# A planner's costs, due times and assignment changed, and unread products placed on TensorE where the plan has it idle

## The chip, the cores and the metric

The kernel runs on one core of one Trainium2 chip. The metric is device time in microseconds, smaller is better. A core has TensorE (PE, matrix products, results in PSUM), VectorE (DVE), ScalarE (ACT), GpSimd (POOL) and SyncE (SP, here only for DMAs). Each engine works through its own list of instructions in order and waits on semaphores.

## What is computed

The input is 128 sequences of 125 frames with 128 features. One token per window of 8 frames is made (117 per sequence, 64 channels), and two layers follow. Cut to what matters:

```
h  = relu(sum_f,d window[f,d] * filt[f,d] * W[f,d,:] + b)        # 8 taps
n  = layernorm(h); a = exp(-softplus(delta(n)))
h += (C(n) * scan(a, (1-a) * B(n) * x(n))) @ Wy + by             # a recurrence over the tokens
n  = layernorm(h); gate = sigmoid(n @ proj.T + b) > 0.5          # 8 bits per token
h += (sign(n) @ sign(sum_e gate_e * W_e)) * scale                # a weight table per bit pattern
n  = layernorm(h)                                                # phases, sin and cos, causal sum
h += sum_k causal(cos_k*v)*cos_q + causal(sin_k*v)*sin_q, / norm
n  = layernorm(h); H = gelu(n @ W1 + b1); p = softmax(H @ Wg + bg)
h += p[best] * (H @ Wd[best] + bd[best])                         # best of 8 experts
```

## The kernel before

The 128 sequences are worked in 16 chunks of 8. A chunk goes through a **front** pass (taps, `conv`; norm 1; recurrence, `delta`, `x`, `b`, `c`, `scan`, `y`; norm 2; gate bits, `gates`, `code`, `alike`, `rank`) and later through a **back** pass (`gather`, `ysum`, `h3`, norm 3, phases and attention, norm 4, `up`, `logits`, `down0` to `down3`, `h5`, store).

Between the two stands a **sort**. All tokens of a group of 8 chunks are put in order of their 8-bit gate pattern, so that a block of 64 tokens shares one 64x64 table of signs. There are two groups. For each the offsets are worked out (`sums` to `block_gates`), 16 `table` steps build the tables, GpSimd scatters the signs of the tokens to DRAM with indirect DMAs (`scatter0`, `scatter1`, L1545, 8 DMAs a chunk), 12 strips are loaded, multiplied and stored (`load_strip` to `store_strip`), and GpSimd gathers the results (`gather0`, `gather1`, L1554, 8 a chunk). Back passes of group 0 can only start when its strips are stored, those of group 1 when theirs are.

**Who does what.** PE makes products and transposes; a job of PE takes one of four PSUM slots (two banks each), and another engine's job that reads the slot gives it back. A norm is: sum and centring on DVE (L1134, L1140), squares on ACT (L958), their sum on DVE (L1149), the power -0.5 on GpSimd (`norm1` to `norm4`, L1523, tiles rstd_a and rstd_b), and the scaling `xn1` to `xn4` (L626, tiles xn_a for norms 1 and 3, xn_b for 2 and 4). Scaling, `ysum` (L1559), `h5` (L1569), `hid_lo` (L1399) can be done by GpSimd or DVE. The transposes of norms are L706, the projections L717, the taps L729, the recurrence's output L753, the gates L760, the routing L905 and L911, the 24 products of each `down` job L922.

**What sets the order.** A planner runs when the kernel is built. The tables `FRONT`, `BACK`, `SORT`, `TABLE_STEP`, `SLOT_STEP` and `STRIP_STEP` hold for each job its engine, its assumed time, the time to landing of a DMA, a due time and what it follows. `all_jobs()` spreads them over chunks, with due times shifted by `FRONT_EACH`, `BACK_FROM`, `BACK_EACH` and `SORT_DUE`. `ELSEWHERE` says for which chunks a job of GpSimd is put on DVE, with another time and due time (through `moved()`). `planned()` then plays the jobs: of those that could begin earliest, the one with the smallest due time is next on its engine. The result is a fixed list per engine and a PSUM slot per PE job. Only these lists go into the kernel; the assumed times do not. Inside a PE job the wait for the slot (`wait_free`) comes first, then the waits for operands, then the products.

In the kernel before, `ELSEWHERE` puts `hid_lo0`, `hid_lo1`, `xn1` and `xn2` of all 16 chunks on DVE; `xn3`, `xn4`, `ysum` and `h5` are GpSimd's in all chunks.

Of the kernel before, what the change touches and what calls it, by code (L numbers as in the profile page):

```python
# [14 lines left out]
ACT = mybir.ActivationFunctionType  # L15
AX = mybir.AxisListType

P = 128
# [45 lines left out]
    ("SP load_x", 0.1, 3.0, 14.6, "", "ACT frames_hi 2, POOL frames_lo 2"),  # L64
    ("ACT frames_hi", 1.04, 0, 1071.1, "SP load_x", "PE conv 2"),
    ("POOL frames_lo", 2.41, 0, 186.6, "ACT frames_hi", ""),
    ("PE conv", 6.76, 0, 323.5, "POOL frames_lo", ""),
    ("ACT odd", 1.04, 0, 58.5, "PE conv", "DVE conv 1"),
    ("DVE conv", 1.35, 0, -621.5, "ACT odd", "PE turn 1"),
    ("PE turn", 0.7, 0, -45.8, "DVE conv", ""),  # L70
    ("ACT turn", 0.58, 0, -414.3, "PE turn", "DVE y 2"),
    ("DVE norm1", 1.59, 0, 216.0, "ACT turn", "POOL xn1 1"),
# [10 lines left out]
    ("ACT delta", 2.15, 0, 1098.2, "PE delta", "DVE scan 1"),  # L83
    ("PE b", 1.04, 0, -113.7, "DVE turn1", ""),
    ("DVE b", 1.2, 0, 853.1, "PE b, ACT x", ""),
    ("DVE scan", 3.51, 0, 271.6, "DVE b, ACT delta", "PE y 1"),
# [12 lines left out]
    ("ACT signs", 0.64, 0, -229.8, "POOL xn2", ""),  # L99
    ("PE gates", 1.32, 0, -507.4, "DVE turn2", ""),  # L100
    ("DVE gates", 1.51, 0, -302.2, "PE gates", ""),
    ("PE code", 0.73, 0, -60.2, "DVE gates", ""),
    ("ACT code", 0.55, 0, 1002.4, "PE code", ""),
    ("PE alike", 1.79, 0, 121.1, "ACT code", ""),
# [26 lines left out]
    ("DVE score", 1.14, 0, 206.6, "PE score", "PE attend 1"),
    ("PE attend", 2.32, 0, -99.2, "DVE score, ACT value", ""),
    ("DVE attend", 1.99, 0, -438.3, "PE attend", "DVE bias 2, POOL xn4 1"),
    ("ACT squares4", 0.64, 0, 610.4, "DVE attend", "DVE squared4 1"),
# [13 lines left out]
    ("ACT logits_t", 0.66, 0, -194.3, "PE logits_t", "PE logits 1"),  # L148
    ("PE logits", 1.27, 0, -488.9, "ACT logits_t", ""),
    ("DVE logits", 1.94, 0, -425.1, "PE logits", "DVE down3 1"),  # L150
    ("ACT zth", 0.27, 0, 343.8, "DVE logits", ""),
# [9 lines left out]
    ("PE turn_gate", 0.33, 0, 788.6, "DVE prob", ""),  # L161
    ("ACT turn_gate", 0.27, 0, 475.8, "PE turn_gate", "PE bias 1"),
    ("PE bias", 0.8, 0, -417.8, "ACT turn_gate", ""),
    ("DVE bias", 0.69, 0, 572.6, "PE bias", "POOL h5 1"),
    ("POOL h5", 1.31, 0, -457.8, "DVE bias, DVE down3", "SP store_out 2"),
    ("SP store_out", 0.1, 3.0, -338.8, "POOL h5", ""),
)
SORT = (
    ("DVE sums", 0.72, 0, 1828.0, "", ""),
    ("PE totals", 0.73, 0, 113.3, "DVE sums", ""),  # L170
    ("DVE totals", 1.12, 0, -115.5, "PE totals", ""),
    ("PE cross", 0.52, 0, -634.0, "DVE totals", ""),
    ("DVE cross", 4.19, 0, -739.1, "PE cross", ""),
    ("PE columns", 1.17, 0, -100.3, "DVE cross", ""),
    ("DVE columns", 1.06, 0, -516.8, "PE columns", ""),
    ("PE block_gates", 0.92, 0, -560.3, "DVE columns", ""),
    ("ACT block_gates", 0.5, 0, -172.6, "PE block_gates", ""),
)
# [4 lines left out]
SLOT_STEP = (
    ("PE slots", 0.73, 0, -403.6, "", ""),
    ("DVE slots", 1.34, 0, -105.8, "PE slots", ""),
    ("POOL scatter0", 5.21, 2.0, 14.4, "DVE slots", ""),
    ("POOL scatter1", 5.21, 2.0, 29.1, "POOL scatter0", ""),
)
STRIP_STEP = (
    ("SP load_strip", 0.2, 3.0, -443.8, "", "PE turn_strip 2"),  # L190
# [1503 lines left out]
```

## Time and profile before

| | |
|---|---|
| median of 3 runs | 920.32 us (915.29 to 921.23) |
| the profiled execution's own time | 918.41 us |
| its span, first to last instruction | 916.6 us |
| mean granted TensorE clock | 0.831 of full speed |
| busy: PE, DVE, ACT, POOL | 774.3, 631.9, 468.7, 500.6 us |
| products of PE | 5708 |
| longest group: `down` products, L922 | 105.3 + 102.1 + 101.9 us |
| indirect DMAs of GpSimd | 135.5 + 135.0 us busy |

Busy time of an engine is the union of its instructions. Products are pipelined, so a mean of about 400 ns for a product of 512 columns is longer than the distance from one start to the next. "Granted clock" is the share of 2.4 GHz that TensorE got; single stretches stand at 0.5 (1.2 GHz) or 1. "Issue" before an instruction is time in which nothing that the profile shows was waited for; ahead of an indirect DMA it is part of its price.

### The profile page before, as it was taken

Reading aid. Unit: us, or ns where it says so; the run is one execution under the profiler, and the core shown is the slowest. Engines: PE = TensorE matmul, PEld = TensorE weight load, DVE = VectorE, ACT = ScalarE, POOL = GpSimd, SP = SyncE. Lnnn points to the kernel's source line nnn. Section 1 sums busy time; section 2 is a strip of 40 time slices with the busy share of each in tenths; the row PEclk is TensorE's granted clock in tenths of the full one; section 3 lists DMA queues with packets and bytes.
Section 4 is the critical chain, followed back from the end, with each engine's and each line's share of the span. In section 5 each row is a group of like instructions: output and inputs, shape, how many; then the busy total and the mean of one; then the engine's idle time right before and its main releaser. Section 6 shows DMA issues by size and latency. Waiting matters only on the chain.

```text
span 916.6 us, 15785 instructions
## 1 busy us (share of the span) xinstructions
PE 774.3 (84%) x5708; PEld 594.0 (65%) x5708; DVE 631.9 (69%) x1255; ACT 468.7 (51%) x645; POOL 500.6 (55%) x417
## 2 busy tenths in 40 slices
PE   4868789989798598838759797799999999999985
PEld 3746667767577476626647575677777777777653
DVE  5658787888567552346455854547999999998854
ACT  2434365565543337624744543766565666665420
POOL 5513143233688850288788878858676767232110
PEclk9967797998577568555658988798999999999987
DMA  6264011110000016420010103631111111000000
GB/s 219 74 226 150 11 52 49 34 50 30 9 22 21 19 42 168 101 51 18 14 29 9 31 11 97 164 84 29 27 27 27 28 27 28 12 11 12 11 11 11
DMA packets 29293, 46.85 MB, mean 51 GB/s; under 512 B 7832, under 2 KB 11800, under 8 KB 28936
## 3 DMA queue, kind: packets, MB, share of 16 engines
q1 hardware_dynamic: 21024, 41.95, 15.1%
q0 software_dynamic: 8192, 3.88, 2.6%
q8 instruction: 47, 0.77, 0.3%
q14 instruction: 30, 0.25, 0.1%
HBM read 23.41 MB, written 22.36 MB: 50 GB/s over the span
## 4 chain that ended last, share of the span: by engine, by line
PE 35%; POOL 20%; issue 12%; ACT 4%; DMA 3%; SPq 2%; DVE 1%; POOLq 0%; ACTq 0%; DVEq 0%
PE slot L922 17%; POOL xs_sorted L1545 11%; POOL yg L1554 4%; PE slot L717 3%; PE slot L905 3%; PE slot L893 2%; POOL rstd_a L1523 2%; ACT frames_or_hid L1090 2%; PE slot L870 1%; PE slot L911 1%; DMA staged<-xs_sorted 1%; SPq L685 1%; PE slot L878 1%; DMA y_sorted<-staged 1%; PE slot L935 1%
## 5 line engine op out<-in xcount | busy, mean ns | idle before, releaser
L1554 POOL DMA_INDIRECT yg<-y_sorted,place x128 | 135.5, 1058 | 54.6 <-issue 41.4
L1545 POOL DMA_INDIRECT xs_sorted<-xs,place x128 | 135.0, 1054 | 39.1 <-issue 37.7
L1316 DVE COPY_PREDICATED slot<-expert_bit,slot 117x512 f32<-117x512 int32 (+2 forms) x192 | 90.4, 471 | 24.9 <-PE slot L922 20.1
L922 PE MATMUL slot<-w_hi,frames_or_hid_hi 128*117 128x512 f32 x256 | 105.3, 411 | 0.0
L922 PE MATMUL slot<-w_lo,frames_or_hid_hi 128*117 128x512 f32 x256 | 102.1, 399 | 0.0
L922 PE MATMUL slot<-w_hi,frames_or_hid_lo 128*117 128x512 f32 x256 | 101.9, 398 | 0.0
L1523 POOL TENSOR_TENSOR rstd_b<-ss_b,power 117x8 f32<-117x8 f32 x32 | 53.4, 1669 | 83.1 <-DVE ss_b L1149 82.9
L1523 POOL TENSOR_TENSOR rstd_a<-ss_a,power 117x8 f32<-117x8 f32 x32 | 55.0, 1718 | 53.3 <-DVE ss_a L1149 53.2
L1528 POOL TENSOR_TENSOR frames_or_hid_lo<-frames_or_hid,frames_or_hid_hi 128x1000 fp32r<-128x1000 f32 x16 | 37.7, 2356 | 68.1 <-ACT frames_or_hid_hi L977 64.6
L1569 POOL TENSOR_TENSOR h<-h_bias,picked 117x512 f32<-117x512 f32 x16 | 24.7, 1543 | 90.7 <-DVE h_bias L1444 90.6
L1090 ACT ACTIVATE frames_or_hid<-slot,kept 128x936 f32<-128x936 f32 x32 | 33.2, 1037 | 64.4 <-PE slot L717 64.4
L729 PE MATMUL slot<-frames_or_hid_hi,taps_hi 128*128 128x472 f32 x128 | 51.6, 403 | 13.7 <-POOL frames_or_hid_lo L1528 13.3
L717 PE MATMUL slot<-xt_hi_a,w_hi 64*128 64x468 f32 x160 | 47.0, 581 | 10.9 <-DVE xt_lo_a L1153 8.9
L922 PEld LDWEIGHTS slot<-w_hi,frames_or_hid_lo 128*117 128x117 f32 x256 | 46.6, 182 | 14.2
L922 PEld LDWEIGHTS slot<-w_hi,frames_or_hid_hi 128*117 128x117 f32 x256 | 46.9, 183 | 13.1 <-issue 0.7
L922 PEld LDWEIGHTS slot<-w_lo,frames_or_hid_hi 128*117 128x117 f32 x256 | 46.7, 183 | 12.2
L729 PE MATMUL slot<-frames_or_hid_lo,taps_hi 128*128 128x472 f32 x128 | 49.8, 389 | 0.0
L729 PE MATMUL slot<-frames_or_hid_hi,taps_lo 128*128 128x472 f32 x128 | 49.6, 388 | 0.0
L1399 DVE TENSOR_TENSOR frames_or_hid_lo<-frames_or_hid,frames_or_hid_hi 128x936 fp32r<-128x936 f32 x32 | 42.3, 1322 | 10.4 <-ACT frames_or_hid_hi L1097 9.8
L706 PE MATMUL slot<-kept,xn_b 117*128 117x117 f32 x128 | 22.4, 306 | 26.0 <-POOL xn_b L626 13.1
L982 ACT ACTIVATE odd_or_qphase<-slot,kept 64x936 f32<-64x936 f32 x16 | 16.6, 1038 | 50.6 <-PE slot L729 50.6
L717 PE MATMUL slot<-xt_hi_a,w_lo 64*128 64x468 f32 x160 | 38.8, 477 | 0.0
(214 smaller groups left out, 2083.9 us busy)
## 6 DMA issues: line engine op xcount, KB each, us to landing
frames_or_hid<-x_dram SPq DMA_DIRECT2D x16, 500.0 KB, 3.7
xs_sorted<-strip_xt SPq DMA_DIRECT2D x24, 256.0 KB, 3.3
staged<-xs_sorted SPq DMA_DIRECT2D x48, 128.0 KB
y_sorted<-staged SPq DMA_DIRECT2D x48, 128.0 KB
h_kept<-h SPq DMA_DIRECT2D x16, 234.0 KB
...
xs_sorted<-xs,place POOLq DMA_INDIRECT x128
```

The costliest lines, as they stand in the source:

```text
L717: mm = pe.matmul(ps(job, c)[:, h, 0:COLS], w(name)[rows(h), k * P:k * P + P], norm[n][part][rows(h), :], start=(i == 0), stop=(i == 2))
L729: mm = pe.matmul(conv_ps(c)[:, h, :, :], tap[:, f:f + 2, :].rearrange("p f k -> p (f k)"), frame[:, c % 2, h::2, f:f + LEN + 1], start=(n ...
L905: mm = pe.matmul(ps("logits_t", c)[0:CH, 0, 0:COLS], route_w[:, k, h, :], tokens[:, k, h, :], start=(n == 0), stop=(n == 7))
L922: mm = pe.matmul(ps(name, c)[0:LEN, i, :], tokens[:, k, s % 2, cols(s // 2)], w("w_down")[:, down], start=(n == 0), stop=(n == 5))
L1090: act.activation(hid[:, k, :, :], halves(ps(name, c)), ACT.Gelu, bias=par("b_up")[:, k:k + 1]).then_inc(drains(name, c), 1)
L1316: dve.copy_predicated(pairs[:, :, :, 0, :], mask, pairs[:, :, :, 1 << k, :]).then_inc(select_dve, 1)
L1399: dve.tensor_tensor(hid_lo[:, k, :, :], hid[:, k, :, :], hid_hi[:, k, :, :].bitcast(F32), ALU.subtract).then_inc(hid_lo_ready, 1)
L1523: pool.tensor_tensor(tok(norm[n]["rstd"]), tok(norm[n]["ss"]), tok(power), ALU.pow).then_inc(rstd_ready[n], 1)
L1528: pool.tensor_tensor(frames_lo[:, c % 2, :, :], frames[:, c % 2, :, :], frames_hi[:, c % 2, :, :].bitcast(F32), ALU.subtract).then_inc(fra ...
L1545: pool.indirect_dma_start(xs_dram[g % 2], bass.IndirectOffsetOnAxis(place[0:LEN, q:q + 1], 0), xs[0:LEN, c * SEQS + 2 * p + h, :], None).t ...
L1554: pool.indirect_dma_start(yg[c % 2][0:LEN, 2 * p + half_, :], None, y_dram[g], bass.IndirectOffsetOnAxis(place[0:LEN, q:q + 1], 0)).then_i ...
L1569: pool.tensor_tensor(tok(h5[c % 2]), tok(h4_bias), tok(picked), ALU.add).then_inc(h5_ready, 1)
```

## The change

Three things change; no job's arithmetic does.

1. **The planner's tables.** Assumed times of PE change by up to about 0.5 us (`value` 1.42 to 1.92, `alike` 1.79 to 1.64, `x` and `b` 1.04 to 1.09), those of some other jobs by little (`norm` of GpSimd 1.78 to 1.71, `cross` 4.19 to 3.59). All due times change.
2. **The assignment.** `xn1` and `xn2` are on DVE only for chunks 8 to 15 and go back to GpSimd for chunks 0 to 7. `h5`, `ysum`, `xn3` and `xn4` move from GpSimd to DVE for chunks 0 to 5. `hid_lo0` and `hid_lo1` stay.
3. **Products that nobody reads.** When the planner places a PE job, it notes the idle time ahead of it in the plan, as a count of products. The kernel issues that many behind the wait for the job's slot and ahead of the job: a matrix of ones by 512 columns of ones, bf16, written to the first bank of the job's own slot, which the job then overwrites. Jobs of chunk 0 get none.

```diff
-FRONT_EACH, BACK_FROM, BACK_EACH = 66.69, 1291.8, 49.83
+FRONT_EACH, BACK_FROM, BACK_EACH = 106.1, 2150.7, 129.02

 SORT_DUE = (
-    (518.6, (-601.7, 36.59), (752.1, 52.04), (-295.2, 42.29)),
-    (1052.1, (-155.3, 13.77), (1503.6, 18.51), (485.6, 8.98)),
+    (794.2, (-1213.7, 50.08), (675.8, 94.46), (-232.8, 81.07)),
+    (1643.1, (392.6, 22.0), (1922.3, 33.18), (996.9, 2.13)),
 )

 ELSEWHERE = {
-    "POOL hid_lo0": ("DVE hid_lo0", 1.17, 762.6, range(0, 16)),
-    "POOL hid_lo1": ("DVE hid_lo1", 1.39, -384.7, range(0, 16)),
-    "POOL xn1": ("DVE xn1", 0.69, -299.9, range(0, 16)),
-    "POOL xn2": ("DVE xn2", 0.69, 335.6, range(0, 16)),
+    "POOL hid_lo0": ("DVE hid_lo0", 1.17, 897.7, range(0, 16)),
+    "POOL hid_lo1": ("DVE hid_lo1", 1.39, 727.6, range(0, 16)),
+    "POOL h5": ("DVE h5", 0.74, -289.4, range(0, 6)),
+    "POOL ysum": ("DVE ysum", 0.79, -590.2, range(0, 6)),
+    "POOL xn1": ("DVE xn1", 0.69, -845.9, range(8, 16)),
+    "POOL xn2": ("DVE xn2", 0.69, 421.4, range(8, 16)),
+    "POOL xn3": ("DVE xn3", 0.69, -5.4, range(0, 6)),
+    "POOL xn4": ("DVE xn4", 0.69, -875.5, range(0, 6)),
 }
 LAG = 0.3
+
+SPARE_SHARE, SPARE_US = 0.6, 0.22
...
     free, order = ...
+    spare = {}
...
         begin, eng, key = min(choices)
+        if eng == "PE":
+            spare[key[0].split()[1], key[1]] = min(16, int((begin - free[eng]) * SPARE_SHARE / SPARE_US))
...
-    return order, slot_of
+    return order, slot_of, spare
...
             def job(name, c):
                 wait_free(pe, name, c)
+
+                if spare[name, c] and c:
+                    for _ in range(spare[name, c]):
+                        pe.matmul(ps(name, c)[:, 0, :].rearrange("p (k n) -> p k n", k=4), ones_bf[:, :], ones_bf[:, :].unsqueeze(1).broadcast_to([P, 4, P]),
+                                  start=True, stop=True)
```

Two rows of the tables as a sample of the rest:

```diff
-    ("PE value", 1.42, 0, -105.8, "DVE turn3", ""),
+    ("PE value", 1.92, 0, 92.1, "DVE turn3", ""),
-    ("DVE cross", 4.19, 0, -739.1, "PE cross", ""),
+    ("DVE cross", 3.59, 0, 48.6, "PE cross", ""),
```

## Rows read from the trace of the kernel before

**Rows 1.** The page: busy time of each engine, and granted TensorE clock in 40 slices.

```profile
PE 774.3 (84%) x5708; PEld 594.0 (65%) x5708; DVE 631.9 (69%) x1255; ACT 468.7 (51%) x645; POOL 500.6 (55%) x417
...
PEclk9967797998577568555658988798999999999987
...
```

**Rows 2.** Busy time by stretch of the span: the view of windows.

```profile
core 0: us, PE busy (x) PEld busy (x) DVE busy (x) ACT busy (x) POOL busy (x), PEclk, DMA share, GB/s
...
22.00:115.00 93.00, 73.31 (x401) 58.27 (x399) 63.55 (x93) 38.48 (x53) 27.35 (x14) 0.80 0.33 113
115.00:230.00 115.00, 106.91 (x813) 82.47 (x812) 97.62 (x160) 66.28 (x102) 39.73 (x20) 0.92 0.15 43
230.00:308.00 78.00, 60.83 (x488) 49.91 (x486) 46.74 (x109) 34.08 (x51) 61.43 (x53) 0.68 0.08 20
308.00:395.00 87.00, 73.79 (x846) 58.60 (x847) 41.26 (x67) 48.88 (x67) 37.35 (x30) 0.66 0.33 83
395.00:554.00 159.00, 118.79 (x786) 90.63 (x785) 89.85 (x219) 76.68 (x106) 129.81 (x121) 0.70 0.10 25
554.00:600.00 46.00, 36.15 (x495) 28.24 (x499) 19.49 (x33) 27.49 (x32) 38.03 (x35) 0.78 0.55 145
600.00:860.00 260.00, 254.95 (x1674) 189.52 (x1664) 231.32 (x487) 160.59 (x215) 149.01 (x123) 0.99 0.10 24
...
```

**Rows 3.** The chain of waits in order of time (start us, us, what), steady stage.

```profile
728.61 5.76 PE slot L922 x24
734.77 5.54 PE slot L922 x24
752.37 5.76 PE slot L922 x24
...
```

**Rows 4.** The chain of waits from 395 to 554 us, shares by line.

```profile
by line: POOL xs_sorted L1545 35.2%; issue 30.4%; POOL yg L1554 18.3%; POOL rstd_a L1523 5.1%; POOL rstd_b L1523 3.2%; POOL ysum L1559 3.0%; POOL xn_a L626 2.7%; POOL h L1569 1.6%; DMA xs_sorted<-xs,place 1.4%; POOL xn_b L626 0.7%; POOLq L1
...
```

**Rows 5.** Groups of GpSimd's instructions, 395 to 554 us: busy us, mean ns, idle before.

```profile
L1545 POOL DMA_INDIRECT xs_sorted<-xs,place x64 | 65.0, 1016 | 19.1 <-issue 19.1
L1554 POOL DMA_INDIRECT yg<-y_sorted,place x33 | 35.1, 1064 | 9.6 <-issue 9.4 <-POOL ysum L1559 0.2
...
L1559 POOL TENSOR_TENSOR ysum<-yg,kept 117x512 f32<-117x512 bf16 x5 | 5.8, 1164 | 0.1
L626 POOL TENSOR_TENSOR xn_a<-xc_a,rstd_a 117x512 f32<-117x512 f32 x5 | 5.2, 1044 | 0.4
L626 POOL TENSOR_TENSOR xn_b<-xc_b,rstd_b 117x512 f32<-117x512 f32 x3 | 3.2, 1077 | 0.2
L1569 POOL TENSOR_TENSOR h<-h_bias,picked 117x512 f32<-117x512 f32 x2 | 2.6, 1303 | 0.1
```

**Rows 6.** The tile of norm a on VectorE, whole span: min/median/max ns.

```profile
L626 DVE TENSOR_TENSOR xn_a<-xc_a,rstd_a x16: 666/684/695, 34.5 to 373.0; 117x512 f32<-117x512 f32 x16
...
```

**Rows 7.** Groups of GpSimd's instructions, 554 to 600 us.

```profile
L1559 POOL TENSOR_TENSOR ysum<-yg,kept 117x512 f32<-117x512 bf16 x2 | 2.3, 1174 | 0.0
L626 POOL TENSOR_TENSOR xn_b<-xc_b,rstd_b 117x512 f32<-117x512 f32 x2 | 2.1, 1042 | 0.2
...
```

**Rows 8.** TensorE's waits, whole span: us in total, times, longest us.

```profile
PE slot L706 <- POOL xn_b L626: 13.1, 3, 4.7
PE slot L706 <- DVE xn_b L626: 12.9, 2, 12.3
...
PE slot L717 <- DVE xt_lo_a L1153: 8.9, 3, 6.1
...
```

**Rows 9.** TensorE's instructions in order of time: start us, us, what.

```profile
323.99 1.01 PE L780 MATMUL slot<-smalls 117*117 117x468 bf16 x2
324.94 1.00 PE L788 MATMUL slot<-onehots_t 32*117 32x117 bf16 x8
...
```

**Rows 10.** The chain of waits from 308 to 350 us, shares by line.

```profile
by line: PE slot L717 22.6%; PE slot L729 13.2%; PE slot L760 8.1%; PE slot L753 7.1%; PE slot L706 4.6%; issue 4.6%; PE slot L788 4.4%; PE slot L780 4.4%; SPq L685 3.9%; PE slot L796 3.8%; SPq L680 2.7%; PE slot L856 2.6%; ACT odd_or_qphas
...
```

More of the change, by code:

```diff
@@ L63 @@
 FRONT = (
[L64 to L72, printed above, removed]
[10 rows of a table removed]
@@ L83 @@
[L83 to L86, printed above, removed]
[12 rows of a table removed]
[L99 to L104, printed above, removed]
@@ L105 @@
-    ("ACT alike", 0.97, 0, 721.0, "PE alike", "PE rank 1"),
-    ("PE rank", 0.8, 0, -176.5, "ACT alike", ""),
-    ("ACT rank", 0.2, 0, 825.5, "PE rank", ""),
+    ("SP load_x", 0.1, 3.0, 317.5, "", "ACT frames_hi 2, POOL frames_lo 2"),
+    ("ACT frames_hi", 1.04, 0, 1202.6, "SP load_x", "PE conv 2"),
+    ("POOL frames_lo", 2.41, 0, 518.1, "ACT frames_hi", ""),
+    ("PE conv", 6.83, 0, 322.8, "POOL frames_lo", ""),
+    ("ACT odd", 1.04, 0, 282.0, "PE conv", "DVE conv 1"),
+    ("DVE conv", 1.35, 0, -1364.8, "ACT odd", "PE turn 1"),
@@ new lines @@
+    ("PE turn", 0.7, 0, -117.2, "DVE conv", ""),
+    ("ACT turn", 0.58, 0, -676.3, "PE turn", "DVE y 2"),
+    ("DVE norm1", 1.59, 0, 187.1, "ACT turn", "POOL xn1 1"),
[10 rows of a table added]
+    ("ACT delta", 2.15, 0, 605.8, "PE delta", "DVE scan 1"),
+    ("PE b", 1.09, 0, -737.3, "DVE turn1", ""),
+    ("DVE b", 1.2, 0, 313.0, "PE b, ACT x", ""),
+    ("DVE scan", 3.51, 0, 1098.7, "DVE b, ACT delta", "PE y 1"),
[12 rows of a table added]
+    ("ACT signs", 0.64, 0, -529.1, "POOL xn2", ""),
+    ("PE gates", 1.32, 0, -734.2, "DVE turn2", ""),
@@ L108 @@
+    ("DVE gates", 1.46, 0, 174.6, "PE gates", ""),
+    ("PE code", 0.67, 0, -201.4, "DVE gates", ""),
+    ("ACT code", 0.55, 0, 978.7, "PE code", ""),
+    ("PE alike", 1.64, 0, 788.8, "ACT code", ""),
+    ("ACT alike", 0.97, 0, 860.8, "PE alike", "PE rank 1"),
+    ("PE rank", 0.8, 0, -189.5, "ACT alike", ""),
+    ("ACT rank", 0.2, 0, 987.9, "PE rank", ""),
 )
 BACK = (
-    ("SP load_h2", 0.1, 2.5, -588.7, "", "DVE h3 2"),
-    ("POOL gather0", 5.26, 2.0, 227.9, "", "POOL ysum 2"),
-    ("POOL gather1", 5.26, 2.0, 75.6, "POOL gather0", ""),
@@ L131 @@
[L131 to L134, printed above, removed]
[13 rows of a table removed]
[L148 to L151, printed above, removed]
@@ L152 @@
-    ("DVE prob", 2.09, 0, 376.0, "ACT zth", "PE turn_gate 1"),
[8 rows of a table removed]
[L161 to L166, printed above, removed]
+    ("SP load_h2", 0.1, 2.5, -1659.9, "", "DVE h3 2"),
+    ("POOL gather0", 5.26, 2.0, 365.7, "", "POOL ysum 2"),
@@ new lines @@
+    ("POOL gather1", 5.26, 2.0, -376.2, "POOL gather0", ""),
+    ("POOL ysum", 1.21, 0, 586.5, "POOL gather0, POOL gather1", "DVE h3 1"),
[9 rows of a table added]
+    ("ACT enc", 1.04, 0, 722.2, "PE enc", "PE phase 1"),
+    ("PE phase", 1.36, 0, -920.7, "ACT enc", ""),
+    ("ACT phase", 1.2, 0, 691.9, "PE phase", "ACT sin 1"),
+    ("PE value", 1.92, 0, 92.1, "DVE turn3", ""),
+    ("ACT value", 0.6, 0, -573.8, "PE value", "PE attend 1"),
+    ("DVE fold", 1.28, 0, 805.4, "ACT phase", ""),
+    ("ACT sin", 2.45, 0, -29.7, "DVE fold", "PE score 1"),
@@ new lines @@
+    ("PE score", 1.31, 0, 332.4, "ACT sin", ""),
+    ("DVE score", 1.14, 0, 925.4, "PE score", "PE attend 1"),
+    ("PE attend", 2.4, 0, -303.3, "DVE score, ACT value", ""),
+    ("DVE attend", 1.69, 0, 230.4, "PE attend", "DVE bias 2, POOL xn4 1"),
+    ("ACT squares4", 0.64, 0, 1175.3, "DVE attend", "DVE squared4 1"),
[13 rows of a table added]
+    ("ACT logits_t", 0.66, 0, -235.5, "PE logits_t", "PE logits 1"),
+    ("PE logits", 1.32, 0, -1063.8, "ACT logits_t", ""),
+    ("DVE logits", 2.04, 0, 619.9, "PE logits", "DVE down3 1"),
@@ L167 @@
+    ("ACT zth", 0.27, 0, 86.5, "DVE logits", ""),
+    ("DVE prob", 2.09, 0, 1344.7, "ACT zth", "PE turn_gate 1"),
[8 rows of a table added]
+    ("PE turn_gate", 0.41, 0, 896.9, "DVE prob", ""),
+    ("ACT turn_gate", 0.27, 0, 470.8, "PE turn_gate", "PE bias 1"),
+    ("PE bias", 0.95, 0, -637.1, "ACT turn_gate", ""),
+    ("DVE bias", 0.69, 0, 1000.5, "PE bias", "POOL h5 1"),
+    ("POOL h5", 1.51, 0, -477.6, "DVE bias, DVE down3", "SP store_out 2"),
+    ("SP store_out", 0.1, 3.0, -285.6, "POOL h5", ""),
 )
 SORT = (
-    ("DVE sums", 0.72, 0, 1828.0, "", ""),
@@ L170 @@
-    ("PE totals", 0.73, 0, 113.3, "DVE sums", ""),
-    ("DVE totals", 1.12, 0, -115.5, "PE totals", ""),
-    ("PE cross", 0.52, 0, -634.0, "DVE totals", ""),
-    ("DVE cross", 4.19, 0, -739.1, "PE cross", ""),
[L174 to L177, printed above, removed]
+    ("DVE sums", 0.72, 0, 1120.7, "", ""),
+    ("PE totals", 0.73, 0, -179.5, "DVE sums", ""),
@@ L178 @@
+    ("DVE totals", 1.12, 0, 670.3, "PE totals", ""),
+    ("PE cross", 0.52, 0, -1399.7, "DVE totals", ""),
+    ("DVE cross", 3.59, 0, 48.6, "PE cross", ""),
+    ("PE columns", 1.17, 0, -252.7, "DVE cross", ""),
+    ("DVE columns", 1.06, 0, -1021.3, "PE columns", ""),
+    ("PE block_gates", 0.92, 0, -850.8, "DVE columns", ""),
+    ("ACT block_gates", 0.5, 0, -696.8, "PE block_gates", ""),
 )
 TABLE_STEP = (
-    ("PE table", 0.65, 0, -137.8, "", ""),
-    ("ACT table", 0.8, 0, -54.5, "PE table", ""),
+    ("PE table", 0.65, 0, 415.6, "", ""),
@@ L182 @@
+    ("ACT table", 0.8, 0, -925.0, "PE table", ""),
 )
 SLOT_STEP = (
[L184 to L187, printed above, removed]
+    ("PE slots", 0.73, 0, -323.8, "", ""),
+    ("DVE slots", 1.31, 0, 588.8, "PE slots", ""),
+    ("POOL scatter0", 5.21, 2.0, 660.6, "DVE slots", ""),
+    ("POOL scatter1", 5.21, 2.0, 83.6, "POOL scatter0", ""),
@@ L188 @@
 )
 STRIP_STEP = (
[L190 to L195 removed]
+    ("SP load_strip", 0.2, 3.0, 154.3, "", "PE turn_strip 2"),
+    ("PE turn_strip", 0.73, 0, 57.4, "SP load_strip", ""),
@@ L196 @@
+    ("ACT turn_strip", 1.02, 0, 320.4, "PE turn_strip", "PE block_y 2"),
+    ("PE block_y", 1.29, 0, -1407.6, "ACT turn_strip", ""),
+    ("ACT block_y", 1.02, 0, -382.3, "PE block_y", "SP store_strip 2"),
+    ("SP store_strip", 0.2, 3.0, -556.6, "ACT block_y", ""),
 )
@@ L533, in tower @@
         select_dve, h5_ready = sem("select_dve"), sem("h5_ready")
-        order, slot_of = planned()
+        order, slot_of, spare = planned()
         fills_of, drains_of, free_of, filled_so_far, drained_so_far = {}, {}, {}, [0] * SLOTS, [0] * SLOTS
```

13 lines of the change are left out of this document (removed), and 104 rows, old and new, of tables (BACK, FRONT).

## The prediction

> **What bounds the kernel now.** I started with the page: its slices and clock digits, then busy time by stage, then the chain of waits. The page [rows 1] shows TensorE (PE) busy 84% of the span, GpSimd (POOL) 55%, and clock digits that sit between 5 and 8 from the fourth slice to the 27th and at 9 behind them. The stretches [rows 2] say where each engine is the limit:
> - 22 to 230 us (front passes): PE 73.31 of 93 and then 106.91 of 115 us, VectorE (DVE) 97.62 of 115. POOL is two thirds idle.
> - 230 to 308: POOL 61.43 of 78. That is the scatter of group 0.
> - 308 to 395: no engine full; granted clock 0.66, so about two thirds of it at 1.2 GHz.
> - 395 to 554: POOL 129.81 of 159, PE 118.79 at a clock of 0.70.
> - 600 to 860: PE 254.95 of 260 at 0.99. The chain repeats there every 23.76 us (728.61 to 752.37), once per chunk [rows 3].
>
> The chain in 395 to 554 [rows 4] is POOL nearly alone: indirect DMAs 35.2 and 18.3%, "issue" 30.4%, the rest powers, sums and norms of POOL. [Rows 5] give its contents: 97 indirect DMAs take 65.0 + 35.1 us and stand behind 19.1 + 9.4 us of issue; with POOL's 129.81 busy us [rows 2] these 28.5 make 158 of 159 us, the whole stretch. A microsecond taken off POOL here should be a microsecond less of the stretch. As 600 to 860 is PE at full clock with constant work, the end moves by whatever earlier stretches lose.
>
> **Part 1, the assignment.** For chunks 0 to 5 the gathered sum (ysum), both back norms (xn3, xn4) and h5 leave POOL for DVE. Of these, 395 to 554 holds ysum 5 x 1.164, xn_a 5 x 1.044, xn_b 3 x 1.077 and h 2 x 1.303 us: 5.8 + 5.2 + 3.2 + 2.6 = 16.8 us [rows 5]. All belong to chunks 0 to 4, so all go. I take **-16.8**. DVE does such an operation in some 0.7 us, by its own norm row, 0.684 [rows 6]: 15 x 0.7 = 10.5 us more on an engine with 89.85 of 159 busy [rows 2]; that is hidden while DVE has slack. Lower bound of the gain 0 (PE or dependences hold the stretch's length), upper 16.8 + some 5 for the same kinds of operation in 554 to 600, where two sums and two norms take 2.3 + 2.1 us [rows 7]; there PE has queued work and I take 0.
>
> In return xn1 and xn2 of chunks 0 to 7 go back to POOL: 16 operations of some 1.06 us [rows 5] for 16 of 0.684 [rows 6]. POOL has room (39.73 of 115), DVE gets 10.9 us back, and each link becomes 0.37 us longer. If PE waited for each: 16 x 0.37 = +6; if DVE was what held PE: up to -11. PE is 93% busy there, so 0. Cover: POOL's idle share; nothing in the front stage queues behind these but frames_lo and the powers.
>
> **Part 2, the new order.** All due times change; which job stands where on an in-order engine I did not work out for the new rows. The changed due times keep the old sequence in the large: fronts, then sort, then backs, all stretched by 1.6 to 2.6. Locally a job may land before or behind one that waits. The longest waits that one misplaced job causes today are 12.3 us (norm b from DVE), 6.1 and 4.7 [rows 8]. I take 0, bounds -12 and +12.
>
> **Part 3, the products.** Before a PE job the plan's idle time times 0.6, divided by 0.22 us, gives a count of at most 16; jobs of chunk 0 get none. This rule, put to the plan of the kernel before, gives 136 products before 39 jobs: 47 before 22 jobs that waited for a PSUM slot and 89 before 17 jobs that waited for an operand. About 46 fall into the front stage before the sort, 2 or 3 each; the larger bursts (16, 10, 10, 10) stand between the last fronts and the first backs; almost none in the stage where PE is full. I take the same number for the new plan. Each has 512 columns and a 128x128 operand. Nearest rows: 24 of 128x512 take 5.54 us on the chain, 0.231 us each, at 2.4 GHz [rows 3]; at 1.2 GHz two bf16 products of 468 columns start 0.95 us before the next job [rows 9], thus 0.52 for one of 512 columns. So 136 cost 31 us of PE if all run at 2.4 GHz and up to 71 at 1.2. They come behind the wait for the slot and ahead of the wait for the operand. What lies beside a real wait is free, and PE does stop: by [rows 2], 14 in 87 us of 308 to 395 and 40 in 159. Exposed are those where PE now doesn't wait: 115 to 230, where PE stands still 8 us in all. Some 17 products x 0.231 = **+4**. Bounds: 0 and +71. I stay near the low end because by [rows 8] PE waits longest at transposes and gates of late front and early back chunks, where the bursts are planned.
>
> What the products give is clock. By the page the mean is 0.831, so 2 x 0.169 x 916.6 = 310 us run at 1.2 GHz. But in 308 to 350 the chain is PE itself [rows 10]: the lines L717, L760, L753, L706, L788, L780 and L796 make 22.6 + 8.1 + 7.1 + 4.6 + 4.4 + 4.4 + 3.8 = 55% of 42 us, 23 us, at 1.2 GHz almost throughout though PE hardly pauses. A product only fits where PE waits, so it doesn't touch such a stretch once it has begun. I let a third of these 23 us come back at half length, 4 us, and 2 us for 22 to 115 (clock 0.80): **-6**. Bounds 0, and for all of it see rival B.
>
> By the Trainium skill, "TensorE: Matmul & The Clock Gate", Part 1 (The HAM clock gate), the slow clock is the default and activity releases it; by that rule filled waits would keep PE at 2.4 GHz throughout, and the sum would be rival B's.
>
> **Sum**, against this execution's 918.41: 918.4 - 16.8 + 0 + 0 + 4 - 6 = 899.6. The execution lies 1.9 under the median of 920.32, so as a median 901.5; I say 901.
>
> **Rivals.**
> - B, the clock stays up. Then the 23 us of [rows 10] halve (-11.5), and of 36.15 busy us in 554 to 600 at a clock of 0.78, 44% or 16 us halve (-8): 918.4 - 16.8 - 11.5 - 8 + 4 = 886; if three quarters of the slow work in 22 to 115 (40% of 73.31, 29 us) halve as well, another -11: 875. For it: bursts of up to 16 whole-array products. Against: PE was 85% busy in 308 to 395 [rows 2] and still had 0.66, and the bursts run at the start of a wait, so a wait of 12 us leaves PE idle again before the real work.
> - C, the relief of POOL doesn't arrive. PE, at 0.70 clock with 118.79 of 159 busy, or dependences from norm to transposes (13.1 + 12.9 us of waits [rows 8]) hold 395 to 554 at its length. 918.4 + 4 - 3 = 919. Against it: the chain there is POOL.
> - D, slower: products in the way. They stand between slot and operand, planned by waits that the chip need not have. PE is in order, so each delays everything behind it and the slots stay taken. If two thirds of 136 are exposed at 1.2 GHz, 91 x 0.52 = 47: 918.4 - 16.8 + 47 - 6 = 943; with half of them at 2.4 GHz, 931. It decides from 23 us exposed on, some 44 products at 1.2 GHz. For it: 47 products wait for slots, and the plan knows nothing of the clock.
> - The products may also do nothing at all for the clock; that is 899.6 + 6, in my range.
>
> **Numbers.** A (901, own range 892 to 910) 0.43, B 0.20, C 0.19, D 0.18. A measurement here tells about 1%, 9 us, from no change. Faster by over 1%, below 911: A nearly whole and B, 0.62. Within 1%: C, 0.19, with scraps of A and D, 0.21. Slower: 0.17. Range 878 to 931: below lies a third of B, above somewhat over half of D.
>
> **What would show it.** POOL's busy time in the stretch of late scatters and early gathers falls by about 17 us with the chain still POOL, and PE's steady stage begins some 17 to 20 us earlier; the norm line appears on POOL 16 times in the first 230 us. For the products: a new group of 128x512 bf16, 100 to 160 of them, mean start distance near 0.23 us; granted clock up from 0.831 to 0.85 or so in A, above 0.90 in B. In D, PE has more busy time than before in the first 230 us and front chunks come at longer intervals. The prediction is wrong if the steady stage isn't 23.7 us per chunk, if DVE becomes what ends POOL's waits in 395 to 554, or if a new wait over 12 us stands in PE's order.

## The result, and the profile after

The changed kernel takes 923.45 us (median of 20 runs, 912.87 to 929.08) where the kernel before took 916.18 in the same sittings (20 runs, 913.35 to 922.02): a ratio of 1.0051, 95% interval 1.0027 to 1.0074. Five of the 20 executions after, more than 1.5% above the fastest, are counted as slow and left out of the ratio, which is therefore not the quotient of the two medians (1.008); over all 20 the means are 0.7% apart. I had said 901. The time lies inside the range of 878 to 931, but the forecast "faster by over 1%" is wrong: this is the case "within 1%", on its slow side, and in size it is rival C (919).

The page of the kernel after: busy time of each engine, TensorE's granted clock in 40 slices, and the new group of products.

```profile
PE 791.5 (86%) x5823; PEld 586.9 (64%) x5823; DVE 644.1 (70%) x1263; ACT 474.2 (52%) x646; POOL 501.2 (55%) x409
...
PEclk9959598899575957776557977999999999999998
...
L748 PE MATMUL slot<-ones_bf 128*128 128x512 bf16 x115 | 43.8, 499 | 4.3 <-DVE xt_lo_b L1167 1.8
```

Its windows, with the columns of [rows 2] and over the same stretches:

```profile
22.00:115.00 93.00, 73.05 (x385) 55.32 (x384) 64.21 (x81) 36.80 (x50) 38.25 (x22) 0.78 0.35 113
...
308.00:395.00 87.00, 71.78 (x887) 57.39 (x886) 46.60 (x73) 50.96 (x71) 37.01 (x29) 0.74 0.33 89
395.00:554.00 159.00, 123.76 (x791) 86.92 (x792) 90.12 (x216) 73.37 (x101) 126.95 (x114) 0.70 0.12 28
...
600.00:860.00 260.00, 252.91 (x1587) 183.13 (x1586) 238.65 (x497) 164.04 (x218) 141.06 (x118) 1.00 0.09 22
```

The mean granted clock of the profiled execution rose from 0.831 to 0.856, as case A had it. But POOL's stretch holds 126.95 busy us against 129.81 [rows 2], not 17 less. GpSimd's groups in 395 to 554 us of the kernel after (columns of [rows 5]) say why:

```profile
L1559 POOL DMA_INDIRECT xs_sorted<-xs,place x64 | 68.0, 1062 | 19.2 <-issue 19.2
L1568 POOL DMA_INDIRECT yg<-y_sorted,place x41 | 44.6, 1087 | 12.2 <-issue 12.2
```

The sums and scalings of [rows 5] are gone, and 41 gathers stand in the stretch instead of 33. So the list does move up. How far is told by the last scatter. The tile that the scatters write, of the kernel before: min/median/max ns, then the start of the first and of the last.

```profile
L1545 POOL DMA_INDIRECT xs_sorted<-xs,place x128: 980/984/1777, 233.9 to 554.0; - x128
```

The same of the kernel after:

```profile
L1559 POOL DMA_INDIRECT xs_sorted<-xs,place x128: 980/987/1973, 236.4 to 544.5; - x128
```

The last scatter starts 9.5 us earlier. From there the end of each chunk's `down3` on TensorE tells how the lead is spent:

| end of `down3`, us | chunk 2 | chunk 3 | chunk 4 | chunk 13 | chunk 14 | chunk 15 |
|---|---|---|---|---|---|---|
| before | 570 | 618 | 645 | 859 | 882 | 905 |
| after | 597 | 622 | 645 | 864 | 887 | 907 |

- Chunk 2 is 27 us later, chunk 3 still 3 us, chunk 4 level: the lead of 9.5 us is gone at 645 us. Even the level is owed to the clock: chunk 4 takes 26.8 us in the kernel before, and for 6.8 of them, from 624.5 us on, the granted clock was 0.50 there (see the last section).
- From chunk 4 to 13 the nine chunks take 219 us after, 214 before: 24.3 us each for 23.8 (23.76 in [rows 3]).
- From the end of chunk 13 to that of 15 after takes 43 us, before 46, so 3 us come back at the very end.

Part of the lateness is there before the strips are reached. The transposes of norm 4 of chunk 2 (by the planned lists), in the kernel before and then in the kernel after:

```profile
525.02 0.59 PE L706 MATMUL slot<-kept,xn_b 117*128 117x117 f32 x4 [4.67 <-POOL xn_b L626]
```

```profile
535.69 1.01 PE L715 MATMUL slot<-kept,xn_b 117*128 117x117 f32 x4 [7.86 <-DVE xn_b L635]
```

They are 10.7 us late. On GpSimd's list of after the power of that norm stands behind three scatter jobs that it used to precede, and it runs at 533.20 us instead of 522.07.

The chain of waits after, in the steady stage (start us, us, what; L936 is a `down` job, L726 the projections, L919 `logits_t`):

```profile
819.44 0.85 PE slot L726 x6
820.32 1.05 ACT frames_or_hid L1104
821.39 0.99 ACT frames_or_hid_hi L1111
822.41 1.72 DVE frames_or_hid_lo L1413
824.26 1.88 PE slot L919 x8
...
828.01 5.76 PE slot L936 x24
...
852.26 5.82 PE slot L936 x24
```

A chunk is 852.26 - 828.01 = 24.25 us, and the chain leaves TensorE between `up1` (819.44) and `logits_t` (824.26): it is the way over ACT, ACT and DVE, 3.97 us, that sets the start. The same place of the kernel before:

```profile
793.99 0.83 PE slot L717 x6
794.82 0.25 PE slot L866
795.07 0.58 PE slot L870 x6
795.65 0.11 PE slot L866
795.76 0.58 PE slot L870 x6
796.34 1.70 PE slot L905 x8
```

There `enc` (L717) and `value` (L866 and L870, 1.5 us) run up to `logits_t` (L905) and the chain stays on TensorE. The planned lists agree: before, `up1 9, bias 8, attend 10, enc 11, value 11, logits_t 9`; after, `value` stands behind `up0`, and the list is `up1 9, bias 8, attend 10, enc 11, logits_t 9`. Three things were thus to be told apart: the products, the assignment, and the lists.

### The profile page after: what moved, and what is told of

Its sections match the earlier page's. It is cut to its first block and busy times, and to the rows that moved or that the text cites. A ratio compares the mean times of both kernels' runs of the same rounds, so it can differ in the third digit from the quotient of the medians.

```text
span 918.3 us, 15984 instructions
## 1 busy us (share of the span) xinstructions
PE 791.5 (86%) x5823; PEld 586.9 (64%) x5823; DVE 644.1 (70%) x1263; ACT 474.2 (52%) x646; POOL 501.2 (55%) x409
## 5 line engine op out<-in xcount | busy, mean ns | idle before, releaser
L1568 POOL DMA_INDIRECT yg<-y_sorted,place x128 | 138.1, 1079 | 61.5 <-issue 48.8
L1559 POOL DMA_INDIRECT xs_sorted<-xs,place x128 | 137.3, 1072 | 43.9 <-issue 38.1
L936 PE MATMUL slot<-w_hi,frames_or_hid_hi 128*117 128x512 f32 x256 | 107.1, 418 | 0.2
L936 PE MATMUL slot<-w_lo,frames_or_hid_hi 128*117 128x512 f32 x256 | 102.6, 401 | 0.0
L936 PE MATMUL slot<-w_hi,frames_or_hid_lo 128*117 128x512 f32 x256 | 102.5, 400 | 0.0
L1583 POOL TENSOR_TENSOR h<-h_bias,picked 117x512 f32<-117x512 f32 x10 | 12.9, 1294 | 88.4 <-DVE h_bias L1458 88.4
L936 PEld LDWEIGHTS slot<-w_hi,frames_or_hid_hi 128*117 128x117 f32 x256 | 47.1, 184 | 15.7 <-DVE picked L1334 3.0
L936 PEld LDWEIGHTS slot<-w_hi,frames_or_hid_lo 128*117 128x117 f32 x256 | 47.0, 183 | 14.5
L726 PE MATMUL slot<-xt_hi_a,w_hi 64*128 64x468 f32 x160 | 43.8, 540 | 13.4 <-DVE xt_lo_a L1167 9.2
L936 PEld LDWEIGHTS slot<-w_lo,frames_or_hid_hi 128*117 128x117 f32 x256 | 47.2, 184 | 11.9
L748 PE MATMUL slot<-ones_bf 128*128 128x512 bf16 x115 | 43.8, 499 | 4.3 <-DVE xt_lo_b L1167 1.8
```

The lines of the kernel that those rows point to most:

```text
L726: mm = pe.matmul(ps(job, c)[:, h, 0:COLS], w(name)[rows(h), k * P:k * P + P], norm[n][part][rows(h), :], start=(i == 0), stop=(i == 2))
L748: pe.matmul(ps(name, c)[:, 0, :].rearrange("p (k n) -> p k n", k=4), ones_bf[:, :], ones_bf[:, :].unsqueeze(1).broadcast_to([P, 4, P]), st ...
L936: mm = pe.matmul(ps(name, c)[0:LEN, i, :], tokens[:, k, s % 2, cols(s // 2)], w("w_down")[:, down], start=(n == 0), stop=(n == 5))
L1559: pool.indirect_dma_start(xs_dram[g % 2], bass.IndirectOffsetOnAxis(place[0:LEN, q:q + 1], 0), xs[0:LEN, c * SEQS + 2 * p + h, :], None).t ...
L1568: pool.indirect_dma_start(yg[c % 2][0:LEN, 2 * p + half_, :], None, y_dram[g], bass.IndirectOffsetOnAxis(place[0:LEN, q:q + 1], 0)).then_i ...
```

## The experiments

Ratios are to the kernel before on the same chip, with 95% intervals; the kernel before had medians of 918.20, 915.90, 918.58 and 914.01 us in the four sittings (e1 to e4; e5 to e8; e9 to e12; e13 and e14).

### e1 to e4: the parts

e1, after without products:

```diff
-SPARE_SHARE, SPARE_US = 0.6, 0.22
+SPARE_SHARE, SPARE_US = 0.0, 0.22
```

> The changed kernel with a count of 0 for every product; tables and assignment stay. Theory T1 (products give back about what they take, tables and assignment bring nothing to the end): ratio to before 0.997 to 1.004, POOL-bound stretch still about 9 us shorter. Rival T2 (products gain, tables or assignment lose 10 us and more): 1.012 or more. Rival T3 (products lose 10 us and more and hide a gain of the assignment): 0.985 to 0.992. The granted clock falls back from 0.856 to about 0.83 in all three.

Measured: 921.88 us, 1.0055 (1.0027 to 1.0083), clock 0.841.

e2, the kernel before with the rule for products (136 of them) and nothing else:

```diff
+SPARE_SHARE, SPARE_US = 0.6, 0.22
...
+        if eng == "PE":
+            spare[key[0].split()[1], key[1]] = min(16, int((begin - free[eng]) * SPARE_SHARE / SPARE_US))
```

> The kernel before with the same rule for products and nothing else: 136 products by its own plan. T1: 1.002 to 1.008, granted clock 0.85 to 0.87. T2: 0.985 to 0.997. T3: 1.010 to 1.020.

Measured: 923.77 us, 1.0056 (1.0032 to 1.0080), clock 0.858.

e3, the kernel before with the new assignment; the moved jobs' due times are those of the jobs they replace:

```diff
-    "POOL xn1": ("DVE xn1", 0.69, -299.9, range(0, 16)),
-    "POOL xn2": ("DVE xn2", 0.69, 335.6, range(0, 16)),
+    "POOL h5": ("DVE h5", 0.74, -457.8, range(0, 6)),
+    "POOL ysum": ("DVE ysum", 0.79, -641.5, range(0, 6)),
+    "POOL xn1": ("DVE xn1", 0.69, -299.9, range(8, 16)),
+    "POOL xn2": ("DVE xn2", 0.69, 335.6, range(8, 16)),
+    "POOL xn3": ("DVE xn3", 0.69, -138.0, range(0, 6)),
+    "POOL xn4": ("DVE xn4", 0.69, -459.3, range(0, 6)),
```

> The kernel before with the new assignment alone, the moved jobs keeping the due times of before. T1: 0.995 to 1.004, last scatter of group 1 ends some 10 us earlier than 555 us but the steady stage starts when it did. T3 and my prediction's step: 0.980 to 0.990. T2: 1.01 or more if the assignment is what loses.

Measured: 922.97 us, 1.0054 (1.0028 to 1.0080).

e4, after's tables with before's assignment, no products:

```diff
-    "POOL h5": ("DVE h5", 0.74, -289.4, range(0, 6)),
...
-    "POOL xn1": ("DVE xn1", 0.69, -845.9, range(8, 16)),
-    "POOL xn2": ("DVE xn2", 0.69, 421.4, range(8, 16)),
+    "POOL xn1": ("DVE xn1", 0.69, -845.9, range(0, 16)),
+    "POOL xn2": ("DVE xn2", 0.69, 421.4, range(0, 16)),
-SPARE_SHARE, SPARE_US = 0.6, 0.22
+SPARE_SHARE, SPARE_US = 0.0, 0.22
```

> The new costs and due times alone, with the assignment of before and no products. T1: 0.997 to 1.004. T2: 1.01 or more if the tables lose. T3: about 1.0.

Measured: 1018.46 us, 1.1083 (1.1046 to 1.1119). By the ends of `down3` the nine chunks from 4 to 13 take 275 us in e4 for 214 before, 30.6 us each, and chunk 3 takes 73 us for 48. TensorE's longest wait in the steady stage, e4, 750 to 950 us (us in total, times, longest):

```profile
PE slot L711 <- POOL xn_b L631: 26.4, 6, 4.5
```

Of T1's ranges only that for e2 held; e1 and e3 came out just above theirs, and e4 falls under T2's "1.01 or more", which had no such size in mind. What follows. The products of after bring no difference that can be measured (1.0051 with, 1.0055 without, each to about 0.3%). The two traces fit that: `down3` of chunk 4 ends at 645 us with them and at 642 without, and from the end of chunk 13 to that of 15 it takes 43 us with them and 47 without. There they cost some 3.6 us on the way and give as much back at the end. The same rule on the lists of before costs 0.56%. The assignment alone does not bring the gain, though in e3 the last scatter also starts at 544.5. And e4 says that due times are not a part by themselves: with the assignment of before they let TensorE wait for norm 4 of nearly every chunk, up to 4.5 us, which is the larger part of the 6.8 us by which a chunk is longer.

Where e3 loses most of its lead in chunk 2 its timeline shows, TensorE at 540 us (start us, us, what, the idle time before it in brackets):

```profile
540.60 0.39 PE L926 MATMUL slot<-w_hi,frames_or_hid_lo 128*117 128x512 f32 x1
550.27 1.01 PE L850 MATMUL slot<-smalls,staged 128*128 128x128 bf16 x8 [9.29 <-DMA staged<-xs_sorted]
```

The re-made list has the first strips of group 1 (L850) between `down0` and `down1` of chunk 2, and TensorE stands 9.29 us for a strip whose last scatter is not done, with products ready behind it. In the list of before those strips stand behind `turn4` of chunk 3. In e3 `down0` of chunk 2 begins 9.8 us earlier than before and its `down3` ends only 1.9 us earlier; chunk 3 then ends 5 us later than before, which I did not trace further. The 9.29 us are thus read from one trace, and no run changes this place of the list alone.

### e5: the assignment, with every engine's order of before

The order of before on each engine becomes a chain of dependences in the planner; moved jobs are fitted in by their due times. (The PSUM slots are dealt out anew, here as in every run that changes the plan.)

```diff
+def keep_order(jobs):
...
+    for eng, keys in old.items():
+        kept = [(eng + " " + name, c) for name, c in keys if (eng + " " + name, c) in jobs]
+        for a, b in zip(kept, kept[1:]):
+            jobs[b][3].append(a)
```

> The new assignment alone, and every engine keeps the relative order of the kernel before (TensorE's list is identical); the moved jobs are put in by the planner. Theory T4 (POOL's relief is real, about 9 us, but with the assignment alone TensorE's new list stands at the load of strips of group 1 while nothing else is ahead of it, 9.3 us): now 0.985 to 0.995. Rival T5 (the relief can't reach the end whatever the order, as dependences hold TensorE): 0.998 to 1.006, as the assignment alone (1.0054).

Measured: 905.22 us, 0.9898 (0.9870 to 0.9926). e5's tile of the scatters, and its chain of waits in the steady stage:

```profile
L1570 POOL DMA_INDIRECT xs_sorted<-xs,place x128: 980/984/1776, 234.2 to 539.2; - x128
```

```profile
712.69 5.76 PE slot L947 x24
...
736.46 5.76 PE slot L947 x24
```

The last scatter starts 14.8 us earlier than before, the steady stage stands 728.61 - 712.69 = 15.9 us earlier than in [rows 3], and its period is 23.77. The span is 13.2 us shorter. So the relief is real and reaches the end, once the lists are kept. Over all executions it is less than in these two traces: the medians are 10.7 us apart, and the ratio makes it 9.3.

### e6: only the products ahead of a planned wait for an operand

e2 with the 47 products left out that stand before jobs that wait for a slot in the plan; 89 remain.

```diff
+            slot_late = slots[0][0] >= could[eng][key]
-            spare[...] = min(16, ...)
+            spare[...] = 0 if slot_late else min(16, ...)
```

> The kernel before with the 89 products that stand ahead of jobs for which the plan waits for an operand; the 47 ahead of jobs that wait for a PSUM slot are left out. Theory T6 (those 47 stand in the front stage where TensorE is full, and delay everything behind, POOL's scatters with it): last scatter of group 1 back at 555 us (565 with all), ratio 0.994 to 1.001 where all 136 gave 1.0056. Rival T7 (the bursts are what costs): 1.004 to 1.007 still.

Measured: 914.24 us, 0.9988 (0.9966 to 1.0010), clock 0.858. The 47, most of them 2 or 3 at a time in the front stage, are 0.7% of cost (e2 against e6). The tile of the scatters dates it; e2:

```profile
L1555 POOL DMA_INDIRECT xs_sorted<-xs,place x128: 980/984/2807, 242.6 to 563.6; - x128
```

and e6:

```profile
L1556 POOL DMA_INDIRECT xs_sorted<-xs,place x128: 980/984/1885, 235.2 to 555.0; - x128
```

Their first scatter is already 7.4 us apart, and nothing but the 47 differs: the delay comes from the front passes, where [rows 2] have TensorE at 106.91 of 115 us. The other 89 raise the clock of 395 to 554 from 0.70 to 0.79; 57 of them run there. Windows of e6:

```profile
395.00:554.00 159.00, 125.47 (x832) 87.34 (x831) 88.85 (x217) 75.70 (x105) 130.15 (x120) 0.79 0.10 25
```

and yet the last scatter starts at 555.0 for 554.0: the clock rises in a stretch that POOL's 130.15 of 159 us bound.

### e7, e8 and e9: the place of `value`

e7, after with `value` of chunks 7 to 15 behind `enc` and ahead of `logits_t` again:

```diff
+    for c in range(5, CHUNKS - 2):
+        jobs["PE logits_t", c][3].append(("PE value", c + 2))
+        jobs["PE value", c + 2][3].append(("PE enc", c + 2))
```

> The changed kernel, with the job value of chunks 7 to 15 put back to where the kernel before has it, between enc of its chunk and logits_t two chunks before. Theory T8 (the new tables put it one place too early, so that TensorE has nothing ahead of logits_t and stands 0.6 us per chunk for hid_lo of VectorE): steady period from 24.3 back to 23.8 us, ratio to before 0.998 to 1.002 (changed kernel: 1.0051). Rival (the wait only moves): 1.004 to 1.006.

Measured: 940.35 us, 1.0284 (1.0255 to 1.0313), outside both ranges. The planner answered by moving another job: on ScalarE `value` and `squares3` now stand ahead of `logits_t`. TensorE's wait in e7, 650 to 850 us:

```profile
PE slot L928 <- ACT odd_or_qphase L1121: 14.7, 8, 2.1
```

One wait of 0.7 us per chunk was exchanged for one of up to 2.1 (14.7 us in eight times). e7 therefore says nothing on `value`.

e8, the kernel before with `value` of chunks 7 to 15 put behind `up0` of the chunk before, as in after:

```diff
+    for c in range(7, CHUNKS):
+        jobs["PE value", c][3].append(("PE up0", c - 1))
```

> The kernel before with that one job of chunks 7 to 15 moved the other way, behind up0 of the chunk before, and nothing else. T8: period 24.3, ratio 1.004 to 1.007. Rival: 1.000.

Measured: 922.22 us, 1.0053 (1.0030 to 1.0077). TensorE's wait in e8, 650 to 850 us:

```profile
PE slot L907 <- DVE frames_or_hid_lo L1401: 5.7, 8, 0.7
```

The kernel after, same view and stretch:

```profile
PE slot L919 <- DVE frames_or_hid_lo L1413: 5.7, 9, 0.8
```

It is the same wait to a tenth, and the kernel before has none there. One job of 1.5 us in another place of TensorE's list costs half a per cent. It is not quite alone: the planner moved ScalarE's `value` along with it and `squares3` behind `phase`, and on VectorE it put `hid_lo0` ahead of `score` and `logits` ahead of `squared3`. The kernel after shares the moves of `value` and `hid_lo0`, not the other two, and has the same wait.

e9, e7 with `squares3` kept behind ScalarE's `logits_t`:

```diff
+        if c + 3 < CHUNKS:
+            jobs["ACT squares3", c + 3][3].append(("ACT logits_t", c))
```

> The changed kernel with value moved back as in e7_value_back, and squares3 kept behind logits_t on ScalarE's list. e7 showed 2.1 us a chunk before the routing products (logits), because the planner had also put value and squares3 ahead of logits_t on ScalarE. Theory T8: without that the period is 23.8 us and the ratio to before 0.997 to 1.002. Rival (value isn't what costs in the changed kernel): 1.004 to 1.006 or more.

Measured: 918.38 us, 0.9994 (0.9967 to 1.0022), against 1.0051 for after. Its trace is not used here, so what is shown is the time, and not that the wait is gone. ScalarE's `value` and VectorE's `score` moved along with the job. e8 adds the step to the kernel before and loses 0.5%; e9 takes it out of after and gets 0.6% back.

### e10 and e11: products at the end only

15 of the products, those of the last two chunks, behind the last full `down` jobs where the gate and the bias are waited for. e10 puts them on e5, e11 on the kernel before:

```diff
+TAIL_PRODUCTS = {("logits_t", 14): 2, ("bias", 14): 10, ("logits_t", 15): 1, ("bias", 15): 2}
...
+                if (name, c) in TAIL_PRODUCTS:
+                    for _ in range(TAIL_PRODUCTS[name, c]):
+                        pe.matmul(...)
```

> e5_assign_old_order with 15 products in the last two chunks only: 2 and 1 ahead of logits_t, 10 and 2 ahead of bias of chunks 14 and 15. Theory T9 (these keep the clock up in the last 35 us and are the only ones that pay): 0.985 to 0.988 where e5 had 0.9898. Rival: no difference, 0.990.

> The kernel before with these 15 products alone. T9: 0.996 to 0.998, the stretch behind the last but one chunk's down products 2 to 3 us shorter. Rival (the 89 of e6_products_operand gain all over and the tail's share is small): 0.999 to 1.001.

Measured: e10 901.11 us, 0.9828 (0.9799 to 0.9856); e11 913.67 us, 0.9956 (0.9929 to 0.9983). The windows of the tail, first the kernel before, then e11, each from the end of chunk 14's `down3`:

```profile
882.00:917.00 35.00, 20.81 (x88) 13.88 (x86) 15.20 (x41) 5.26 (x8) 2.56 (x2) 0.77 0.04 14
```

```profile
881.00:913.00 32.00, 20.07 (x97) 12.83 (x93) 14.25 (x39) 5.26 (x8) 2.57 (x2) 0.86 0.05 16
```

The clock is 0.86 for 0.77, and 35 us became 32. e10 and e11 both gained a little more than T9 had. Here one chunk is left, TensorE is idle two fifths of the time and every piece of its work is on the path. e10 beats both kernels.

### e12, e13 and e14: which list gives the gain away

e12 is e5 with only TensorE's order kept, e14 with TensorE's and GpSimd's; e13 is e5 without the return of `xn1` and `xn2` (they stay on DVE for all chunks).

```diff
-    for eng, keys in old.items():
+    for eng, keys in [("PE", old["PE"])]:                           # e12
+    for eng, keys in [("PE", old["PE"]), ("POOL", old["POOL"])]:    # e14
```

```diff
-    "POOL xn1": ("DVE xn1", 0.69, -299.9, range(8, 16)),
-    "POOL xn2": ("DVE xn2", 0.69, 335.6, range(8, 16)),
+    "POOL xn1": ("DVE xn1", 0.69, -299.9, range(0, 16)),
+    "POOL xn2": ("DVE xn2", 0.69, 335.6, range(0, 16)),
```

> The new assignment alone with only TensorE's list as before; the planner orders the other engines anew. Theory T4 (TensorE's list alone is what lost the relief): 0.987 to 0.993, as with all lists kept (0.9898). Rival T10 (POOL's list, which puts norm 4 of chunk 3 behind two gathers or later, loses part of it too): 0.995 to 1.001.

Measured: 926.59 us, 1.0103 (1.0075 to 1.0131), above both ranges. My theory that TensorE's list alone gives the gain away falls: its list is that of before here, and the time is worse than with no list kept (e3). GpSimd's timeline shows where it goes. In e5, behind the last scatter:

```profile
539.18 0.98 POOL L1570 DMA_INDIRECT xs_sorted<-xs,place  x1 [0.30 <-issue]
540.19 1.68 POOL L1548 TENSOR_TENSOR rstd_b<-ss_b,power 117x8 f32<-117x8 f32 x1
```

In e12:

```profile
537.71 0.98 POOL L1570 DMA_INDIRECT xs_sorted<-xs,place  x1 [0.30 <-issue]
538.99 1.03 POOL L1579 DMA_INDIRECT yg<-y_sorted,place  x1 [0.30 <-issue]
...
560.41 1.69 POOL L1548 TENSOR_TENSOR rstd_b<-ss_b,power 117x8 f32<-117x8 f32 x1
```

The last scatter is 1.5 us earlier still, but the power of chunk 3's norm 4 now stands behind gathers and runs at 560.41 instead of 540.19. `turn4` of chunk 3 waits for it, and in TensorE's list every strip of group 1 stands behind that `turn4`. But most of the 20 us are older. `turn4` of chunks 2 and 3 on TensorE, in e5:

```profile
517.03 0.59 PE L731 MATMUL slot<-kept,xn_b 117*128 117x117 f32 x4 [1.12 <-DVE xn_b L651]
542.74 0.59 PE L731 MATMUL slot<-kept,xn_b 117*128 117x117 f32 x4 [1.76 <-DVE xn_b L651]
```

In e12:

```profile
532.45 1.01 PE L731 MATMUL slot<-kept,xn_b 117*128 117x117 f32 x4 [8.22 <-DVE xn_b L651]
562.97 0.66 PE L731 MATMUL slot<-kept,xn_b 117*128 117x117 f32 x4 [4.90 <-DVE xn_b L651]
```

Chunk 2 is already 15.4 us behind, and chunk 3 adds 4.8. The power of chunk 2's norm 4, at 509.97 in e5, runs at 529.89 in e12, as it stands behind four more scatter jobs there. The long single wait of 11.8 us for a norm b, which the expectation of e14 below takes for that of chunk 3, lies at 406.62 us, and e5 has it too (11.9).

> e5_assign_old_order without the return of xn1 and xn2 of chunks 0 to 7 to POOL: only ysum, xn3, xn4 and h5 of chunks 0 to 5 move. If the return costs nothing, as the prediction took it: 0.988 to 0.992. If its longer link costs up to the predicted bound of 6 us: 0.983 to 0.987. If VectorE's load of 11 us mattered: 0.993 to 1.000.

Measured: 904.29 us, 0.9886 (0.9841 to 0.9932), like e5's 0.9898: the return of 16 scalings to GpSimd shows neither cost nor gain, to within the 4 us that this interval leaves on either side.

> e12_pe_list_kept with POOL's list kept too, so that norm 4 of chunk 3 stands ahead of the four gathers again. Theory T10 (that norm behind the gathers holds TensorE for 11.8 us and the strips with it): 0.987 to 0.994. Rival (VectorE's or ScalarE's list): still 1.005 to 1.012.

Measured: 909.47 us, 0.9941 (0.9908 to 0.9975), at the upper end of T10's range. Keeping GpSimd's list as well turns 1.0103 into 0.9941, and `turn4` of chunk 2 starts at 524.16, that of chunk 3 at 549.22. The lists of VectorE, ScalarE and SyncE, which differ from e5's, and the slots are the rest to 0.9898, where the intervals overlap.

## Why the prediction was wrong

**What failed first is Part 2, "the new order, 0".** I had a range of 12 us for it and did not look which job stands where in the new lists. Two places decide:
- *The stage of late scatters and strips.* I let 16.8 us off POOL reach the end because the steady stage is constant work. The lists were re-made along with the assignment. In after the last scatter starts 9.5 us earlier, but GpSimd's list puts norm 4 of chunk 2 behind three more scatter jobs, so that its transposes start 10.7 us late, and ten of the twelve strips that stand ahead of its `down2` on TensorE used to stand behind it. Its `down3` ends 27 us late; by chunk 4 the lead is 0. The worth of the lists is seen without the rest of the change in e3 (1.0054) against e5 (0.9898): 1.6%, 14 us, for one and the same assignment; with TensorE's list kept, GpSimd's is the larger part of it (e12, e14). For the lists of after itself this is read from the trace and not shown by a run.
- *`value`.* Half a microsecond per chunk for nine chunks, 5 us. I had written that the prediction is wrong if the steady stage is not 23.7 us per chunk; it is 24.25. e8 and e9 show it from both sides (+0.5% and -0.6%).

**Part 1, -16.8 for the relief: the mechanism stands, the term was too large.** With the lists kept the ratio is 0.9898, which makes 9.3 us (the medians are 10.7 apart, the spans of the two profiled executions 13.2; that of the kernel before lies 2 us above its median), and the last scatter starts 14.8 us earlier. So counting POOL's removed operations gave nearly what the scatters moved, and the steady stage begins 15.9 us earlier. In e5's trace 3 us of that go in a single chunk, at a granted clock of 0.50 (see the last section). The return of `xn1` and `xn2`, forecast at 0, shows no effect within 4 us (e13).

**Part 3, products, +4 and -6.** The price was near in size and in place: on the lists of before 47 slot products cost 0.7%, 6 us, and it arises before the first scatter. But I counted 17 between 115 and 230 us; e2's trace has 12 there and 23 in 22 to 115. The number was 115, not 136: I took the old plan's count for the new one. What they give was argued by a wrong road. The clock did go up as case A had it, 0.831 to 0.856, but my 6 us were to come from 308 to 350 and 22 to 115. I had called the first of these 1.2 GHz almost throughout; its granted clock in the kernel before is 0.65, seven tenths of the time. In after 22 to 115 has a clock of 0.78 for 0.80 [rows 2]; 308 to 395 did rise, to 0.74 for 0.66, and that bought little: without products (e1) the first scatter of all starts 3.2 us earlier (233.2 for 236.4) and the last still 0.9 us earlier (543.6 for 544.5). The only gain that was shown is in the tail, 0.44% (e11), of which the sum had no term. The 74 others of e6 gave no measurable gain (0.9988 with them, 0.9956 with the tail's 15 alone), though they lifted the clock of 395 to 554 to 0.79: that stretch is POOL's. In after, price and gain cancel to the measurement's width (e1).

**Rivals.** B fell: the mean is 0.856, not above 0.90. In after 395 to 554 has a clock of 0.70 with 37 products in it and 0.70 without them before [rows 2]. By the Trainium skill, "TensorE: Matmul & The Clock Gate", Part 1 (The HAM clock gate), activity releases the fast clock. The trace agrees in e6's 0.79 and in the tail, and not in after's 0.70 nor in the falls of the last section, where TensorE was full. Where the clock did rise, it was worth time only where TensorE was the path. C came out in size, but only partly by its mechanism: the scatters did move up, by 9.5 of 16.8 us. C had TensorE's clock or the way from norm to transposes hold the stretch. In e5 the relief arrives, so neither holds it by itself; the order of the lists gives the relief away, in part by making norms late. D was too dear: 136 products cost 0.56%, 5 us net (e2), where it had 25.

**Left open.** After's tables with lists of before were not tried, so how after's own loss divides between GpSimd's and TensorE's lists is open; nor was any run made with GpSimd's list alone kept. How the last 0.4% (e14 to e5) divides between the lists of VectorE, ScalarE and SyncE is open as well.
